# A graph network with a mixture of experts: the experts' lists filled group by group inside the node stage

### What is the reference?

```python
h_attn = _layer_norm(x + y[inv], ln_global_g, ln_global_b)
gate = jax.nn.sigmoid(h_local @ wl.T + h_attn @ wg.T)
h = gate * h_local + (1.0 - gate) * h_attn
ff = jax.nn.relu(h @ ff1_w.T + ff1_b) @ ff2_w.T + ff2_b
return _layer_norm(h + ff, ln2_g, ln2_b)
...
x = x + _L0_gnn_ref(...)
...
gate_logits = x @ gate_w + gate_b                     # x: the normalised rows
topk_vals, topk_idx = jax.lax.top_k(gate_logits, K)   # K = 2 of E = 16
topk_w = jax.nn.softmax(topk_vals, axis=-1)
h = jax.nn.relu(jnp.einsum('bsh,ehf->bsef', x, w1) + b1)
expert_out = jnp.einsum('bsef,efh->bseh', h, w2) + b2
sel = jnp.take_along_axis(expert_out, topk_idx[:, :, :, None], axis=2)
moe = jnp.sum(topk_w[..., None] * sel, axis=2)
```

### What does the change do?

The stage `dispatch` goes. Within the node stage, VectorE's `choose` now also forms the counts of its group, TensorE's `counts` turns them into ranks and totals, and VectorE's `seated` gives out pages to experts as they need them, group by group, so that an expert's pages need not be neighbours. GpSimd's `scatter` sends a group's tiles to `disp_d`: groups 0 to 3 inside the loop over turns, groups 4 to 6 behind it. The rows to be scattered (`fo`) get three buffers. The node stage's order changes too: the attention branch's first normalisation step moves from VectorE to ScalarE (`level`), its gain and offset become two passes over the whole group behind `choose`, and the logits of a group come behind the gate on TensorE and ScalarE. `fT` and `tT` share memory with `equal`.

```diff
@@ gpsimd
+            def scatter(g, part):
+
+                pool.wait_ge(to_r, g + 1)
+                for k in part:
+                    for q in range(2):
+                        pool.indirect_dma_start(A["disp_d"], bass.IndirectOffsetOnAxis(K.pos[:, q, g * GRP + k:g * GRP + k + 1], 0),
+                                                fo[:, g % 3, k, :], None).then_inc(sc[g % 3], 16)
...
             for n in range(NG + 1):
                 g = n - 1
                 if 0 < n < NG:
                     pool.wait_ge(sta, n + 1)
-                    deviation(rsa, mva).then_inc(rsa_r, 1)
+                    shifted(rsa, sha, mva).then_inc(rsa_r, 1)
                 if n + 1 < NG:
                     gather_rows(n + 1)
+                if g >= 3:
+                    scatter(g - 3, SETS[1])
                 if n < NG:
                     pool.wait_ge(stl, n + 1)
                     deviation(rsl, mvl).then_inc(rsl_r, 1)
                 if n + 1 < NG:
-                    gather_sums(n + 1, FIRST4)
+                    gather_sums(n + 1, tiles)
                 if g >= 0:
                     pool.wait_ge(stb, g + 1)
                     deviation(rsb, mvb).then_inc(rsb_r, 1)
-                if n + 1 < NG:
-                    gather_sums(n + 1, SETS[1])
+                if 2 <= g < NG - 1:
+                    scatter(g - 2, SETS[0])
                 if g >= 0:
                     pool.wait_ge(stx, g + 1)
                     shifted(rsx, shx, mvx).then_inc(rsx_r, 1)
+            scatter(NG - 3, tiles)
+            scatter(NG - 2, tiles)
+            scatter(NG - 1, tiles)
@@ tensor
                 for k in tiles:
-                    if g and k == GRP - 1:
-                        pe.wait_ge(lgt_r, g)
+                    if g > 1 and k == GRP - 1:
+                        pe.wait_ge(lgt_r, g - 1)
+                        pe.wait_ge(pl_r, g - 1)
...
+            def counts(g):
+                pe.wait_ge(oc_r, g + 1)
+                pe.wait_ge(lgt_r, g + 1)
+                pe.wait_ge(hp_f, min(g + 2, NG))
+                width = EX * (GRP + 1)
+                pe.matmul(seat[:, 1:width], K.upper[:, :], oc[:, :, :].rearrange("p e t -> p (e t)")[:, 1:width], start=True, stop=False)
+                pe.matmul(seat[:, 1:width], K.ones[:, :], run[:, :, :].rearrange("p e t -> p (e t)")[:, 0:width - 1],
+                          start=False, stop=True)
+                pe.matmul(total, K.ones[:, :], run[:, :, GRP], start=True, stop=True).then_inc(ct_r, 1)
...
                 if g >= 0:
                     hidden(g)
-                if g >= 1:
-                    logits(g - 1)
+                if g >= 2:
+                    counts(g - 2)
                 if g >= 0:
                     back(g)
                 if n < NG:
                     gate(n)
+                if g >= 1:
+                    logits(g - 1)
+            counts(NG - 2)
+            pe.wait_ge(pl_r, NG - 1)
             logits(NG - 1)
+            counts(NG - 1)
@@ scalar
+            def level(n, part):
+                if part[0] == 0:
+                    act.wait_ge(rsa_r, n + 1)
+                for k in part:
+                    act.activation(ha[:, k, :], ha[:, k, :], ACT.Identity, scale=rsa[:, k:k + 1], bias=sha[:, k:k + 1]).then_inc(na_r, 1)
...
                     for i in range(8):
                         rectified(i // 2, i % 2)
-                        if n < NG and i == 3:
-                            act.wait_ge(mn_r, n + 1)
-                            grown(n, 0)
-                        if n < NG and i == 5:
-                            grown(n, 1)
-                        if g >= 1 and i < GRP:
-                            normalised(g - 1, i)
+                        if n < NG and 1 <= i < 5:
+                            level(n, range(2 * i - 2, min(2 * i, GRP)))
+                        if n < NG and i >= 5 and i < 7:
+                            grown(n, i - 5)
...
                 if g >= 1:
+                    for k in tiles:
+                        normalised(g - 1, k)
+                if n < NG:
+                    gate(n)
+                if g >= 1:
                     pairs(fq_r)
                     taken(g - 1)
-                if n < NG:
-                    gate(n)
@@ vector
                 stats(ha, mva, sta)
-                centred(ha, mva, 3)
...
-                dve.wait_ge(rsa_r, n + 1)
-                for k in tiles:
-                    ch.mark(dve.scalar_tensor_tensor(out=ha[:, k, :], in0=ha[:, k, :], scalar=rsa[:, k:k + 1], in1=W.vec[:, 4, :],
-                                                     op0=ALU.mult, op1=ALU.add))
-                ch.wait()
+                dve.wait_ge(na_r, GRP * (n + 1))
+                ch.step(dve.tensor_tensor(ha[:, :, :], ha[:, :, :], row(3), ALU.mult))
+                ch.step(dve.tensor_tensor(ha[:, :, :], ha[:, :, :], row(4), ALU.add))
...
                 stats(hl, mvl, stl)
+                if n >= 3:
+                    seated(n - 3)
                 centred(hl, mvl, 1)
...
+                ch.step(dve.tensor_tensor(oc[:, :, 1:GRP + 1].rearrange("p e t -> p t e"), K.hot[:, group(g), 0, :], K.hot[:, group(g), 1, :], ALU.add))
+                ch.step(dve.tensor_tensor_scan(run[:, :, :].rearrange("p e t -> p (e t)"), same[:, :, :].rearrange("p e t -> p (e t)"),
+                                               oc[:, :, :].rearrange("p e t -> p (e t)"), 0.0, ALU.mult, ALU.add))
+                dve.sem_inc(oc_r, 1)
+
+            def seated(g):
+
+                dve.wait_ge(ct_r, g + 1)
...
+                ch.step(dve.tensor_copy(pad_i[:, :], new))
+                ch.step(dve.tensor_scalar(pad_i[:, :], pad_i[:, :], 8, 8, ALU.logical_shift_right, ALU.logical_shift_left))
...
+                ch.step(dve.tensor_tensor(posf[:, :, :], posf[:, :, :], rank, ALU.add))
+                dve.sem_inc(pl_r, 1)
...
+                ch.step(dve.tensor_tensor(picked[:, :, :, :], K.hot[:, group(g), :, :],
+                                          posf[:, :, :].rearrange("p e t -> p t e").unsqueeze(2).to_broadcast([P, GRP, 2, EX]), ALU.mult))
...
+                ch.step(dve.tensor_reduce(two[:, :, :], picked[:, :, :, :], AX.X, ALU.add))
+                ch.step(dve.tensor_copy(K.pos[:, :, group(g)].rearrange("p q t -> p t q"), two[:, :, :]))
+                dve.sem_inc(to_r, 1)
...
                     if n == 0:
                         scaled(n)
                     attended(n)
-                    if n:
-                        scaled(n)
...
                 if g >= 2:
                     choose(g - 2)
+                if 0 < n < NG:
+                    scaled(n)
                 if n < NG:
                     local(n)
+                if n == NG:
+                    seated(NG - 3)
...
             choose(NG - 2)
+            seated(NG - 2)
             choose(NG - 1)
-
-def dispatch(nc, A, K):
...
+            seated(NG - 1)
```

More of the change, by code:

```diff
@@ L1616, in combine_nodes @@
         lrow = ph.sb("lrow", [PART, GRP, ROW])
-        equal = ph.sb("equal", [PART, GRP, ET], F32)
+        early = ph.sb("early", [P, GRP * ET])
+        equal = early[0:PART, :].rearrange("p (j t) -> p j t", j=GRP)
+        fT = early[:, 0:4 * TOK].rearrange("p (m t) -> p m t", m=4)
+        tT = early[:, 4 * TOK:6 * TOK].rearrange("p (c t) -> p c t", c=2)
         trow = ph.sb("trow", [PART, GRP, ROW])
@@ L1629, in combine_nodes @@
         h = ph.sb("h", [P, GRP, D])
-        fo = ph.sb("fo", [P, GRP, D])
+        fo = ph.sb("fo", [P, 3, GRP, D])
+        oc = ph.sb("oc", [P, EX, GRP + 1])
+        run = ph.sb("run", [P, EX, GRP + 1])
+        same = ph.sb("same", [P, EX, GRP + 1])
+        posf = ph.sb("posf", [P, EX, GRP])
+        picked = ph.sb("picked", [P, GRP, 2, EX])
+        two = ph.sb("two", [P, GRP, 2])
+        pad_i = ph.sb("pad_i", [P, EX], I32)
+        pages = ph.sb("pages", [P, 2, EX])
+        fresh = ph.sb("fresh", [P, EX])
+        upto = ph.sb("upto", [P, EX])
+        base_new = ph.sb("base_new", [P, EX])
+        base_old = ph.sb("base_old", [P, EX])
+        apart = ph.sb("apart", [P, EX])
+        ends = ph.sb("ends", [P, NG + 1, EX])
+        first_row = ph.sb("first_row", [P, 1])
+        owner = ph.sb("owner", [P, 1])
+        owner_i = ph.sb("owner_i", [P, 1], I32)
+        wr = ph.sb("wr", [P, MT])
+        e1 = ph.sb("e1", [P, NT])
         hT = ph.sb("hT", [P, 2, 4, P])
-        tT = ph.sb("tT", [P, 2, TOK])
-        fT = ph.sb("fT", [P, 4, TOK])
         rec = ph.sb("rec", [P, GRP, HEADS])
@@ L1643, in combine_nodes @@
         rsx = ph.sb("rsx", [P, GRP])
+        sha = ph.sb("sha", [P, GRP])
         shx = ph.sb("shx", [P, GRP])
@@ L1653, in combine_nodes @@
         logit = hp[:, 3, 256:256 + GRP * EX]
+        seat = hp[:, 3, 384:384 + EX * (GRP + 1)]
+        total = hp[:, 3, 368:368 + EX]
+        owners = hp[:, 0, 0:MT]
         fr_l, cr_r, eq_r, tp_r, tp_f, tw_r, tw, ep1, ep2 = ph.sems("fr_l cr_r eq_r tp_r tp_f tw_r tw ep1 ep2")
```

(115 more changed lines are left out.)

### What did one profiled run look like?

The page is one execution under the profiler, slowest core; times in us unless marked ns, Lnnn a source line. Parts: engine busy times, 40 slices in busy tenths (PEclk is TensorE's granted clock), DMA queues, the critical chain, the costliest instruction groups (busy, mean ns, idle before and its releaser), DMA issues. The chain is left out here.

```text
span 3449.6 us, 37804 instructions
## 1 busy us (share of the span) xinstructions
PE 2432.4 (71%) x10077; PEld 1592.3 (46%) x10077; DVE 2290.0 (66%) x3286; ACT 1434.8 (42%) x3338; POOL 1828.8 (53%) x1607
## 2 busy tenths in 40 slices
PE   7884067637888888888888846878850399999532
PEld 6732033214444444444444424656640288888310
DVE  7786278859999999999999947887840000000366
ACT  2394055635656666566656523343320022222100
POOL 6486622257777777777777735454207411111463
PEclk8898588869999999999999977888965699999655
DMA  5352433366667766666666752232132466666543
GB/s 175 134 207 31 167 111 124 125 197 191 196 189 198 202 196 193 196 195 191 199 198 192 199 128 65 79 106 73 48 112 103 146 213 204 216 206 206 154 148 103
DMA packets 426947, 544.39 MB, mean 158 GB/s; under 512 B 142590, under 2 KB 367625, under 8 KB 416137
## 3 DMA queue, kind: packets, MB, share of 16 engines
q0 software_dynamic: 67152, 221.92, 21.8%
q1 hardware_dynamic: 213146, 173.73, 16.7%
q10 hardware_dynamic: 146576, 147.87, 13.2%
HBM read 311.81 MB, written 231.58 MB: 158 GB/s over the span
## 5 line engine op out<-in xcount | busy, mean ns | idle before, releaser
L1236 POOL DMA_INDIRECT run_pay<-table,run_ids x798 | 960.4, 1204 | 247.0 <-issue 224.2
L1314 PE MATMUL run_ep<-run_pay,run_mask 128*128 128x260 f32 x1568 | 449.2, 406 | 54.5 <-ACTq L1421 54.4
L1571 DVE TENSOR_TENSOR_SCAN run_hh<-run_da,run_dbx 128x898 f32<-128x898 f32 x224 | 452.9, 2022 | 0.0
L1420 ACT ACTIVATE run_ob<-run_ep 128x260 f32<-128x260 f32 x784 | 301.3, 384 | 312.7 <-PE run_ep L1314 274.1
L2369 DVE COPY exp_xT<-exp_tr 128x512 f32<-128x512 f32 x64 | 44.3, 692 | 567.7 <-PE exp_tr L2301 564.1
L1304 PE MATMUL run_ys<-run_hc,k_ident 128*128 128x448 f32 x896 | 413.2, 590 | 1.8 <-DVE run_hc L1528 1.8
L1314 PEld LDWEIGHTS run_ep<-run_pay,run_mask 128*128 128x128 f32 x1568 | 284.7, 195 | 224.8 <-issue 147.6
L1396 ACT ACTIVATE run_da<-run_dt,run_a_neg 128x448 f32 (+1 forms) x450 | 273.1, 654 | 0.0
L2341 ACT ACTIVATE exp_hT<-exp_hp,exp_w 128x256 f32<-128x256 f32 x256 | 100.5, 475 | 370.4 <-PE exp_hp L2311 370.4
L1528 DVE TENSOR_TENSOR run_hc<-run_hh,run_cc 128x896 f32<-128x896 f32 x224 | 242.5, 1082 | 16.3 <-PE run_cc L1277 2.4
L1520 DVE TENSOR_TENSOR run_pay<-run_pay,run_wp 128x1792 f32<-128x1792 f32 x112 | 225.5, 2014 | 35.5 <-ACT run_pay L1402 35.5
(11 more groups left out here) (379 smaller groups left out, 4522.8 us busy)
## 6 DMA issues: line engine op xcount, KB each, us to landing
agg_d<-run_ob ACTq DMA_DIRECT2D x112, 910.0 KB, 4.8
disp_d<-prj_zero SPq DMA_DIRECT2D x16, 1024.0 KB
exp_xt<-disp_d SPq DMA_DIRECT2D x64, 256.0 KB, 7.8
eout_d<-exp_yo ACTq DMA_DIRECT2D x64, 256.0 KB, 2.2
dtu_d<-min_dtu SPq DMA_DIRECT2D x15, 896.0 KB, 3.6
run_pay<-table,run_ids POOLq DMA_INDIRECT x798
szq_d<-min_szq SPq DMA_DIRECT2D x14, 896.0 KB, 4.6
run_szq<-szq_d SPq DMA_DIRECT2D x14, 896.0 KB, 6.1
```

What stands on the lines that cost most here:

```text
L1236: pool.indirect_dma_start(pay[:, g % RING, k, :], None, A["table"], bass.IndirectOffsetOnAxis(ids[:, g % GPC, k:k + 1], 0)).then_inc(gat[g ...
L1314: pe.matmul(ep[:, k % EB, 0:ROW], mask[:, g % 2, k, :], pay[:, g % RING, k, :], start=True, stop=True).then_inc(ep_r, 1)
L1420: ch.step(act.activation(ob[:, g % 2, k, :], ep[:, k % EB, 0:ROW], ACT.Copy))
L1571: ch.mark(dve.tensor_tensor_scan(hh[:, q, :, :].rearrange("p a t -> p (a t)"), da[:, q, :, :].rearrange("p a t -> p (a t)"), dbx[:, q, :, ...
```

### How long did it take before?

| what | value |
|---|---|
| time, median of 3 runs (lowest to highest) | 3448.72 us (3447.73 to 3451.47) |
| the profiled execution: time, span | 3451.52 us, 3449.6 us |
| busy over the whole span: PE, DVE, ACT, POOL | 71%, 66%, 42%, 53% |
| mean granted clock of TensorE | 0.845 of full speed |
| DVE waits for PE at L2077, 2240 to 2560 us | 44.5 us in 20 waits, longest 8.2 us |

### What was expected?

VectorE was taken to set the node loop's turn, with a serial scatter list behind it. From 3448.7 us, 110 for the tail and 15 for the loop were taken off: about 3324 us, range 3298 to 3352 us.

### Did it help?

The kernel now needs 3.9% less time.

| | before | after |
|---|---|---|
| time, median of the runs (lowest to highest) | 3448.94 us (3447.73 to 3451.47) | 3312.01 us (3310.34 to 3319.27) |
| the profiled execution: time, span | 3451.52 us, 3449.6 us | 3311.14 us, 3309.4 us |
| busy over the span: PE, DVE, ACT, POOL | 71%, 66%, 42%, 53% | 73%, 69%, 44%, 56% |
| mean granted clock of TensorE | 0.845 | 0.860 |
| bytes moved | 544.39 MB | 538.00 MB |

The ratio is 0.9607, with a 95% interval from 0.9594 to 0.9620: the kernel is 3.9% faster, by 136.9 us. The 6.4 MB that are gone are the rows that the dispatch stage loaded again. The busy times hardly change (GpSimd 1828.8 us before, 1847.4 us after); what changes is what stands beside what.

What follows compares the result with a forecast made beforehand.

Steps and rivals of the forecast that it cites:

- 110 us for the tail: End of node stage to experts: 42 scatters left at 1.27 us, 53 us; experts start near 2615 us, 110 us saved.
- 15 us for the loop: Node loop: 15 us less in sum, mostly from its first and last turns.
- position arithmetic: Behind the loop: some twenty small VectorE operations and three matmuls a group, to hide behind the first two scatter lists.
- stage switch: Between the last scatters and the experts: 10.26 us, as before the change.
- VectorE's idle time for TensorE's second feed-forward product: Node loop: most of about 8 us a group should go with the logits moved behind that product.
- new VectorE arithmetic: Node loop: a cost of about 5 us a group, set against the idle time that goes.
- the first and last turns: Node loop: where most of the 15 us gain was expected.
- the risk: GpSimd in the node loop: 27 us of transfers against some 25 us idle a group, about filling its period in three groups.
- the cost of a scatter in it: Node loop: about 1.9 us for each of fourteen more transfers, 27 us; 2.57 us seen where VectorE was busy, not 0.96.
- The way to slower: Node loop: GpSimd the limit throughout, 56 scatters at 2.2 us add 123 us, about 3461 us; chance of slower 0.03.

### Why was the prediction right?

The main cause of the measured 136.9 us is the tail: from GpSimd's last step of the node loop to the start of the experts it took 173.6 us and takes 64.8 us. The second cause is the order of TensorE's and ScalarE's work inside the loop, which ends 28.9 us earlier (1.5 us of them come from ahead of the node stage). The prediction said 110 us for the tail and 15 us for the loop, 3324 us in sum; measured are 3312.01 us, and the difference is mainly the loop's.

**The tail: 110 us said, 109 us measured.** The prediction counted the scatters left behind the loop, 42 of 98, at 1.27 us each, from GpSimd's last step on, and took the position arithmetic to be hidden. All three hold. The list of scatters took 124.0 us and takes 53.3 us, 70.7 us less; of the 39.4 us that lay between GpSimd's last step and its first scatter (stage switch, counts, positions, the loading of the rows) 0.2 us are left, as VectorE ends this arithmetic at 2552 us while GpSimd scatters until 2576 us; the stage switch got 1.1 us longer (11.32 against 10.26 us). That is 70.7 + 39.2 - 1.1 = 108.8 us. That the issue of a scatter is the unit was shown by a run with 42 more of them behind the loop: its tail was 53.3 us longer, 1.27 us for each.

**The loop: 15 us said, 29 us measured.** The direction and the mechanism were right, the size was half. The prediction said that VectorE's idle time for TensorE's second feed-forward product, about 8 us a turn, would go when the logits move behind that product. It did: 55.8 us of such waits in the node stage became none. With the order of TensorE and ScalarE alone put into the kernel before, it took 39.4 us less; which of the two engines' orders matters more was not run. The prediction charged about 5 us a turn of new VectorE arithmetic; the trace has 4.6 us for the page positions and 0.9 us for the counts, and the normalisation's move to ScalarE gives 1.6 us back (a run with it back on VectorE had 63.8 us a turn against 62.2). From 58.8 us a turn with the order alone, these make 58.8 + 4.6 + 0.9 - 1.6 = 62.7 us; the last two steady turns measured 62.2 us, the one before them 65.0. The prediction also said that the gain would come mostly from the first and last turns, and that holds: of the 27.0 us from the second turn to the loop's end, 10.7 us come from the turn that has logits but no counts yet (56.0 us in place of 66.7) and 7.1 us from the stretch behind the last steady turn, and three steady turns give 8.5 us together.

**The term that was off: the loop's 15 us, and the cost of a scatter in it.** The prediction gives no working for the 15 us. It set GpSimd's load beside them as the risk: fourteen more transfers a turn at about 1.9 us, between the 2.57 us of one row in the loop and the 0.96 us of the tail, would about fill its turn. The row of 2.57 us was the longest of its kind in that trace; the median of those 49 gathers was 1.86 us, and that of the other 49 gathers of the loop 1.24 us. In the two steady turns with fourteen scatters these took 17.0 us a turn, 1.21 us each and 0.30 us of issue between them, 1.51 us in place of 1.9. GpSimd kept 2.88 us and 2.23 us of idle time ahead of two of its statistics in each such turn. With these scatters taken out of the loop, the loop took 405.0 us from its second turn to its end, with them 404.7 us: they cost nothing there, since VectorE sets the turn (58.2 us busy of 62.2).

**The way to slower** that the prediction named, GpSimd as the limit throughout with all 56 scatters at 2.2 us lengthening the loop by 123 us to about 3461 us, did not come about, for the same reason.

What stays open: the experts and the finish took 2.5 us less (722.2 against 724.7 us), but in three more runs with the same stages behind the changed node stage they took 723.0, 724.1 and 724.8 us, so no effect of the new page order is shown. A run with the logits put back ahead of the product lost 64.8 us of the gain, but it mixes two waits (19.1 us for the product, 65.1 us for counts that had to follow the logits), so all that it says of the order's worth inside the changed kernel is the one turn free of counts, 12.4 us longer.

### What carries over to other kernels?

A stage whose list runs on one engine alone is worth its issue time when that list can go beside a stage set by another engine: multiply the items moved by the time of one, and check that the host stage keeps some idle time on the issuing engine in each turn. What stays behind is counted the same way, so the rest of the tail here is still the 42 scatters that could not go out earlier. When an engine that sets a turn waits for a second one, look first at what the second one does ahead of the awaited product that nobody needs yet.

### What did the runs show of the hardware?

An indirect transfer's issue on GpSimd is held while VectorE runs a long operation with two inputs in SBUF, and only until that operation ends: a scatter that started at 2335.14 us beside a `TENSOR_TENSOR` that ended at 2336.30 us took 2.01 us, ending 0.85 us behind it, while the next, beside a list of short operations of under half a microsecond each, took 0.99 us, and those in the tail 0.96 us. Gathers are held alike; this one started 0.09 us behind such an operation and ended 1.00 us behind its end:

```profile
2357.53 2.02 DVE L2126 TENSOR_TENSOR com_hl<-com_hl,cmw_vec 128x1792 f32<-128x1792 f32 x1
2357.62 2.93 POOL L1737 DMA_INDIRECT com_yg<-ym_d,k_rank  x1 [0.17 <-issue]
```

In the turn from 2352.60 to 2414.80 us all eight transfers that took more than 1.6 us met such an operation, of 1.2 to 2.0 us, and ended 0.82 to 1.00 us behind its end. All VectorE operations over 1 us in that turn have two inputs in SBUF, so no run here shows whether a long one with a single input would hold a transfer too. The Trainium skill's page "SBUF — State Buffer", section "A bandwidth-pool intuition that's wrong (but worth ruling out)", describes a transfer issued by GpSimd beside a VectorE copy as a stall until VectorE's operation ends, not as a sharing of bandwidth. The trace agrees on the stall, for these operations; the transfer's end came 0.82 to 1.00 us behind VectorE's and not about 115 ns behind it, as that section has it. So the cost of one transfer in a busy loop is not a constant to be read from the longest row: fourteen of them averaged 1.21 us.
